# Four layers on one core: up products in five and a half chunks, gate logits in column groups, the last stage's first weights loaded earlier and its rms scale stored per row

## What was changed

The third of 96 features of gate and up becomes a full chunk, 64 features of the gate and 64 of the up half (`G2`, `U2`), and a half chunk, the last 32 of each. The half chunk's 64 weight columns are used twice, for the first and for the second half of the tokens, with outputs on partitions 0 to 63 and 64 to 127. ScalarE and VectorE then do the third chunk in three parts. The same holds for the shared expert. The logits use a group of 32 output rows for each tile of 128 tokens in a block, and four full transposes turn them back. Selected rows carry their rms scale (1026 numbers), which GpSimd works out; the first eight weight chunks of the last stage are issued behind the third store of rows, and no sum of squares is taken there any more.

```diff
+HALF = P // 2
+TAIL = FI - 2 * P - HALF
+G2, U2 = slice(0, HALF), slice(HALF, P)
+def tail_rows(a):
+    return slice(a * HALF, a * HALF + TAIL), slice(a * HALF + TAIL, (a + 1) * HALF)
+def up_product(pe, out, tail_out, w, x, m, h, n):
+    lo = (2 * m + h) * P
+    for j in range(KT):
+        if (m, h) != (FM - 1, 1):
+            mm = pe.matmul(out, w[:, j, lo:lo + P], x[:, j, :], start=(j == 0), stop=(j == KT - 1))
+        else:
+            for a in range(2):
+                mm = pe.matmul(tail_out[a * HALF:(a + 1) * HALF, :], w[:, j, lo:lo + HALF],
+                               x[:, j, a * n // 2:(a + 1) * n // 2], start=(j == 0), stop=(j == KT - 1),
+                               skip_group_check=True)
+    return mm
...
 # gate logits
-        mm = pe.matmul(k.ps[0:NE, n, :], k.gate_w[:, j, :], k.x2nt[n][:, j, :], start=(j == 0), stop=(j == KT - 1))
+        for i in range(BT):
+            mm = pe.matmul(k.ps[i * SUB:(i + 1) * SUB, n, 0:P], k.gate_w[:, j, :], k.x2nt[n][:, j, i * P:(i + 1) * P],
+                           start=(j == 0), stop=(j == KT - 1), skip_group_check=True)
...
 # their transposes
-            for t in range(NT):
-                if t % BT == 0:
-                    pe.wait_ge(s["logits_out"], t // BT + 1)
-                mm = pe.transpose(ps[:, inner.bank(("logitsT",)), t * NE:(t + 1) * NE],
-                                  logit_rows[0:NE, t * P:(t + 1) * P], c(k, "ident")[0:NE, 0:NE])
+            for n in range(NB):
+                pe.wait_ge(s["logits_out"], n + 1)
+                mm = pe.transpose(ps[:, inner.bank(("logitsT",)), n * P:(n + 1) * P], logit_rows[:, n, :], c(k, "ident"))
...
 # the experts' up products
+                    b = ps[:, up_bank[p][m], :]
                     for h in range(2):
-                        for j in range(KT):
-                            lo = h * FI + m * P
-                            mm = pe.matmul(ps[0:FROWS[m], up_bank[p][m], h * CAP:(h + 1) * CAP],
-                                           w[:, j, lo:lo + FROWS[m]], k.xet[p][:, j, :],
-                                           start=(j == 0), stop=(j == KT - 1))
+                        mm = up_product(pe, b[:, h * CAP:(h + 1) * CAP], b[:, CAP:CAP + CAP // 2], w, k.xet[p], m, h, CAP)
...
 # ScalarE, third chunk of an expert
+                act.activation(k.silu_e[p][U2, FM - 1, :], b[G2, 0:CAP], ACT.Silu)
+                tail, tails = b[:, CAP:CAP + CAP // 2], (k.silu_e[p][:, FM - 1, :], k.he[p][:, FM - 1, :])
+                for a in range(2):
+                    gate, up = tail_rows(a)
+                    ins = act.activation(tails[a][up, 0:CAP // 2], tail[gate, :], ACT.Silu)
...
 # VectorE, third chunk of an expert
+                dve.tensor_tensor(k.he[p][0:HALF, FM - 1, :], b[U2, 0:CAP], k.silu_e[p][U2, FM - 1, :], ALU.mult)
+                for a in range(2):
+                    _, up = tail_rows(a)
+                    ins = dve.tensor_tensor(k.he[p][HALF:HALF + TAIL, FM - 1, a * CAP // 2:(a + 1) * CAP // 2], tail[up, :],
+                                            tails[a][up, 0:CAP // 2], ALU.mult)
...
 # SyncE, selection
                 sp.wait_ge(s["score_out"], (n + 1) * BT)
+                sp.wait_ge(s["rms_out"], n + 1)
                 sp.dma_start(k.kept.rearrange("(t p) d -> p t d", p=P)[:, n * BT:(n + 1) * BT, :],
                              rows[:, n * BT:(n + 1) * BT, :]).then_inc(k.rows_stored, 16)
+                if n == NB - 2:
+                    sp.wait_ge(s["out_t"], NB * KT)
+                    sp.wait_ge(s["kvo_out"], KT)
+                    for i in range(SLOTS):
+                        sp.dma_start(k.xnt[:, i * CH:(i + 1) * CH], io["chunks"][i]).then_inc(k.chunk_in[i], 16)
...
 # GpSimd, selection
+                    rms = rows[:, (n - 1) * BT:n * BT, 2 * D + 1]
+                    pool.wait_ge(s["ln_rstd"], n)
+                    pool_done(pool, pool.tensor_tensor(mean_square, mv[:, :, 1], rstd, ALU.mult))
+                    pool_done(pool, pool.tensor_tensor(mean_square, mean_square, rstd, ALU.mult))
+                    pool_done(pool, pool.tensor_scalar(mean_square, mean_square, 1.0, 1e-6, ALU.mult, ALU.add))
+                    pool.tensor_tensor(rms, mean_square, c(k, "neghalf")[:, 0:BT], ALU.pow).then_inc(s["rms_out"], 1)
...
 # VectorE, last stage
-            square_mean(lambda j: hidden_of(sel, j), s["rms_in"])
-            dve.wait_ge(s["rms_out"], 1)
             for j in range(ST):
-                ins = dve.tensor_scalar(xs[:, j, :], hidden_of(sel, j), rstd[:, j:j + 1], None, ALU.mult)
+                ins = dve.tensor_scalar(xs[:, j, :], hidden_of(sel, j), sel[:, j, 2 * D + 1:ROW], None, ALU.mult)
```

More of the change, by code:

```diff
@@ L35 @@
 FFT = FF // P
-ROW = 2 * D + 1
+ROW = 2 * D + 2
 _AT = {}
@@ L262, in gated_linear_attention @@
     stats2, mv2, rstd2, ve2, shift2 = tiny(BT, 6), tiny(BT, 2), tiny(BT), tiny(BT), tiny(BT)
-    assert put.at <= k.arena_size - KT * NE
+    assert put.at <= k.arena_size - KT * SUB
     cq, ck, own, pre = c(k, "cq"), c(k, "ck"), c(k, "own"), c(k, "pre")
@@ L776, in shared_up @@
         inner.free(pe, (what, n, m))
-        for j in range(KT):
-            lo = h * FI + m * P
-            mm = pe.matmul(k.ps[0:FROWS[m], inner.bank((what, n, m)), :], up[:, j, lo:lo + FROWS[m]],
-                           k.x2nt[n][:, j, :], start=(j == 0), stop=(j == KT - 1))
-        mm.then_inc(inner.filled, 1)
+        b = k.ps[:, inner.bank((what, n, m)), :]
+        up_product(pe, b, b[:, 0:BW // 2], up, k.x2nt[n], m, h, BW).then_inc(inner.filled, 1)
 def shared_down(k, pe, outer, n, i, h_out, q):
@@ L800, in shared_silu @@
     inner.full(act, ("g", n, m))
[L801 to L805, removed]
+    g, silu = k.ps[:, inner.bank(("g", n, m)), :], k.silu_shared[q % 2]
+    if m < FM - 1:
+        act.activation(silu, g, ACT.Silu).then_inc(s["silu_out"], 1)
+        act.wait_ge(s["silu_out"], q + 1)
+        act.sem_inc(inner.empty(("g", n, m)), 1)
+        return
+    act.activation(silu[U2, :], g[G2, :], ACT.Silu)
+    inner.full(act, ("u", n, m))
+    b = k.ps[:, inner.bank(("u", n, m)), :]
+    tails = silu, k.h_shared[n % 2][:, m, :]
+    for a in range(2):
+        gate, up = tail_rows(a)
+        ins = act.activation(tails[a][up, 0:BW // 2], b[gate, 0:BW // 2], ACT.Silu)
+    ins.then_inc(s["silu_out"], 1)
 def shared_hidden(k, dve, inner, n, m, s, q):
-    r = FROWS[m]
+    h, silu = k.h_shared[n % 2][:, m, :], k.silu_shared[q % 2]
     inner.full(dve, ("u", n, m))
     dve.wait_ge(s["silu_out"], q + 1)
-    dve.tensor_tensor(k.h_shared[n % 2][0:r, m, :], k.ps[0:r, inner.bank(("u", n, m)), :],
-                      k.silu_shared[q % 2][0:r, :], ALU.mult).then_inc(s["h_out"], 1)
+    b = k.ps[:, inner.bank(("u", n, m)), :]
+    if m < FM - 1:
+        dve.tensor_tensor(h, b, silu, ALU.mult).then_inc(s["h_out"], 1)
+        dve.wait_ge(s["h_out"], q + 1)
+        dve.sem_inc(inner.empty(("u", n, m)), 1)
+        return
+    dve.tensor_tensor(h[0:HALF, :], k.ps[U2, inner.bank(("g", n, m)), :], silu[U2, :], ALU.mult)
+    tails = silu, h
+    for a in range(2):
+        _, up = tail_rows(a)
+        half = slice(a * BW // 2, (a + 1) * BW // 2)
+        ins = dve.tensor_tensor(h[HALF:HALF + TAIL, half], b[up, 0:BW // 2], tails[a][up, 0:BW // 2], ALU.mult)
+    ins.then_inc(s["h_out"], 1)
     dve.wait_ge(s["h_out"], q + 1)
-    dve.sem_inc(inner.empty(("u", n, m)), 1)
+    for what in "gu":
+        dve.sem_inc(inner.empty((what, n, m)), 1)
 def shared_add(k, dve, outer, n, i):
@@ L829, in route_and_shared @@
     put = Place(k.arena, k.routing_at, k.arena_size)
-    logit_rows, gate_b = put(T), put(NE)
+    logit_rows, gate_b = put(NB, P), put(NE)
     E_ = NT * NE
@@ L972, in _ @@
             inner.full(dve, ("logitsT",))
-            dve.tensor_copy(x, ps[:, inner.bank(("logitsT",)), 0:E_]).then_inc(s["abs_in"], 1)
+            turned = ps[:, inner.bank(("logitsT",)), :].rearrange("p (t e) -> p t e", e=SUB)
+            dve.tensor_copy(te(x), turned[:, :, 0:NE]).then_inc(s["abs_in"], 1)
             dve.wait_ge(s["abs_in"], 1)
@@ L1131, in silu @@
                         act.wait_ge(s["h_out"], FM * (e - 2) + m + 1)
-                    r = FROWS[m]
-                    act.activation(k.silu_e[p][0:r, m, :], ps[0:r, up_bank[p][m], 0:CAP],
-                                   ACT.Silu).then_inc(s["silu_out"], 1)
+                    b = ps[:, up_bank[p][m], :]
+                    if m < FM - 1:
+                        act.activation(k.silu_e[p][:, m, :], b[:, 0:CAP], ACT.Silu).then_inc(s["silu_out"], 1)
+                act.activation(k.silu_e[p][U2, FM - 1, :], b[G2, 0:CAP], ACT.Silu)
+                tail, tails = b[:, CAP:CAP + CAP // 2], (k.silu_e[p][:, FM - 1, :], k.he[p][:, FM - 1, :])
+                for a in range(2):
+                    gate, up = tail_rows(a)
+                    ins = act.activation(tails[a][up, 0:CAP // 2], tail[gate, :], ACT.Silu)
+                ins.then_inc(s["silu_out"], 1)
```

(37 more changed lines are left out.)

14 lines of the change are left out of this document (1 added, 13 removed).

## What the kernel has to compute

```python
# first feed-forward layer: x is layernorm(x), T = 2048, D = 512, E = 16, K = 2, I = 352, CAP = 256
logits = xt @ gate_w.T                                  # (T, 16)
scores = sqrt(softplus(logits))
idx = top_k(scores + gate_b, 2)
# each expert takes its first 256 tokens into buf (E, CAP, D)
g = einsum('ecd,eid->eci', buf, W1)
u = einsum('ecd,eid->eci', buf, W3)
out = einsum('eci,edi->ecd', silu(g) * u, W2)
shared = (silu(xt @ Ws1.T) * (xt @ Ws3.T)) @ Ws2.T      # all tokens
return y + shared                                       # y: the pairs weighted and summed
...
# last feed-forward layer: h is layernorm(x)
scores = h @ w_router
idx = sort(top_k(scores, 256))                          # 256 tokens
x = h[idx]
hn = x * rsqrt(mean(x * x) + 1e-6) * ln1_w              # rms norm
# q, k, v of hn, rotary, causal attention, wo, a gated mlp; mixed with x by sigmoid(score)
output = h.at[idx].set(gated)
```

## The kernel as it stood

| | |
|---|---|
| median of 3 runs | 1171.5 us (1168.76 to 1175.6) |
| profiled execution | 1171.88 us, span 1170.1 us |
| granted TensorE clock, mean | 0.957 |
| PE busy | 1058.6 us (90%), 3644 instructions |
| PEld busy | 612.5 us |
| DVE, ACT, POOL busy | 467.1, 286.7, 235.3 us |
| DMA | 134.38 MB |

### Profiler output for the unedited kernel

The page is one execution under the profiler, slowest core; times in us unless marked ns, Lnnn a source line. Parts: engine busy times, 40 slices in busy tenths (PEclk is TensorE's granted clock), DMA queues, the critical chain, the costliest instruction groups (busy, mean ns, idle before and its releaser), DMA issues. The chain is left out here.

```text
span 1170.1 us, 10302 instructions
## 1 busy us (share of the span) xinstructions
PE 1058.6 (90%) x3644; PEld 612.5 (52%) x3644; DVE 467.1 (40%) x944; ACT 286.7 (25%) x567; POOL 235.3 (20%) x266
## 2 busy tenths in 40 slices
PE   6799899999979999999989999997987349898998
PEld 3444444444456677777634444443333238774775
DVE  5585765355121111111033432203677826663000
ACT  2215233430001111111111112114753512443000
POOL 2112111002710000000027456422364410000000
PEclk9799999999989999999999999999999569999999
DMA  9600000211576666676243102000042364232440
GB/s 356 272 1 0 1 1 1 91 62 45 201 223 204 221 200 206 218 225 207 63 153 108 56 16 73 0 1 10 0 180 108 144 225 144 90 108 73 135 152 18
DMA packets 52851, 134.38 MB, mean 115 GB/s; under 512 B 5392, under 2 KB 21904, under 8 KB 49984
## 3 DMA queue, kind: packets, MB, share of 16 engines
q1 hardware_dynamic: 42640, 106.91, 27.5%
q0 software_dynamic: 5664, 18.35, 4.6%
q10 hardware_dynamic: 4496, 8.46, 1.9%
HBM read 95.69 MB, written 38.28 MB: 114 GB/s over the span
## 5 line engine op out<-in xcount | busy, mean ns | idle before, releaser
L1092 PE MATMUL ps<-arena 128*128 128x256 f32 (+1 forms) x768 | 171.0, 383 | 8.2 <-DVE arena L1162 8.2
L1092 PEld LDWEIGHTS ps<-arena 128*128 128x128 f32 (+1 forms) x768 | 140.8, 183 | 42.2 <-issue 15.8
L2087 PE MATMUL ps<-arena,xnt 128*128 128x256 f32 x448 | 101.7, 384 | 4.0 <-DVE arena L2244 2.8
L1174 DVE TENSOR_TENSOR arena<-ps,arena 128x256 f32<-128x256 f32 (+1 forms) x48 | 20.3, 423 | 204.2 <-ACT arena L1133 204.2
L2087 PEld LDWEIGHTS ps<-arena,xnt 128*128 128x128 f32 x448 | 85.6, 192 | 20.0 <-issue 5.8
L1211 POOL DMA_INDIRECT arena<-expert_out,small x32 | 34.1, 1066 | 279.9 <-DMA expert_out<-arena 270.9
L1107 PE MATMUL ps<-arena 128*128 128x512 f32 (+1 forms) x192 | 85.1, 592 | 0.0
L779 PE MATMUL ps<-xnt,arena 128*128 128x512 f32 (+1 forms) x192 | 83.5, 593 | 0.0
L1685 PE MATMUL ps<-arena 128*128 128x512 f32 x128 | 64.0, 644 | 13.1 <-DVE rows L1729 9.8
L461 PE MATMUL ps<-arena,xnt 128*128 128x512 f32 x128 | 58.3, 600 | 2.1 <-DVE arena L660 2.0
L1133 ACT ACTIVATE arena<-ps 128x256 f32<-128x256 f32 (+1 forms) x48 | 18.4, 383 | 169.0 <-PE ps L1092 169.0
(11 more groups left out here) (311 smaller groups left out, 1448.4 us busy)
## 6 DMA issues: line engine op xcount, KB each, us to landing
xnt<-in_chunks_dram SPq DMA_DIRECT2D x48, 512.0 KB, 3.5
arena<-in_w_expert_dram SPq DMA_DIRECT2D x16, 1408.0 KB, 6.1
arena<-in_w_expert_dram SPq DMA_DIRECT2D x16, 768.0 KB, 5.3
rows_kept<-rows SPq DMA_DIRECT2D x4, 2050.0 KB, 6.8
expert_in<-arena SPq DMA_DIRECT2D x1, 8192.0 KB, 33.9
arena<-expert_in SPq DMA_DIRECT2D x64, 128.0 KB, 6.6
expert_out<-arena ACTq DMA_DIRECT2D x16, 512.0 KB, 6.6
out_dram<-arena SPq DMA_DIRECT2D x16, 256.0 KB, 2.0
```

The costliest lines, as they stand in the source:

```text
L1092: mm = pe.matmul(ps[0:FROWS[m], up_bank[p][m], h * CAP:(h + 1) * CAP], w[:, j, lo:lo + FROWS[m]], k.xet[p][:, j, :], start=(j == 0), stop= ...
L2087: mm = pe.matmul(bank((what, i))[:, hh * SEL:(hh + 1) * SEL], chunk(what, i)[:, j, hh * P:(hh + 1) * P], ht[:, j, :], start=(j == 0), stop ...
```

## On the chip

Faster: a run takes 1.7% less time than it did.

The changed kernel takes 1152.56 us (median of 4 runs, 1150.29 to 1154.04) against 1170.89 us for the kernel before: ratio 0.9832, 95% interval 0.9808 to 0.9856, 18 us faster. The profiled execution has a span of 1150.3 us (1170.1 before) and a mean granted clock of 0.954 (0.957).

What follows compares the result with a forecast made beforehand. The prediction took TensorE as the limit where most of the change acts, and the routing chain ahead of the first expert. Its terms, 13 + 1.7 + 3 + 6 = 23.7 us off 1171.5, gave 1148 us, range 1135 to 1162.

Steps and rivals of the forecast that it cites:

- Bounded by TensorE in the experts, side by side: Experts' up products: TensorE is the limit, and column groups overlap, as the state update's 0.16 us against 0.44 showed.
- The experts, 13 us forecast: Experts' up products: the 57.9 us third becomes 28.9 plus 14.5 us, saving up to 14.5, counted as 13 us.
- The last block of the shared expert, 1.7 us forecast: Shared expert's up products: 7 us goes, but only the last block's share behind the experts, about 1.7 us, counts.
- The routing, 3 us forecast: Chain ahead of the first expert: logits from 14.1 to perhaps 8 to 10 us, more VectorE operations, 3 us net.
- the 8.2 us wait of TensorE: Ahead of the first expert: TensorE already waits 8.2 us for its rows and would only wait longer.
- The last stage, 6 us forecast: Last stage: gather from 9.07 to perhaps 5.5 us and the 2.58 us before the scaling gone, together 6 us.
- the step that the moved loads, and the work for the scale, have slack in the selection: Selection stage: the moved loads fall into a stage that waits on VectorE and have slack before the gather.
- The other side, slower at 1178 us if the groups did not overlap: Experts: halves not overlapping, 0.14 us or more per 128-column instruction, VectorE delaying routing: about 1178 us; chance of slower 0.03.

Runs made afterwards that it cites:

- the late loads: The changed kernel with the first eight weight chunks of the last stage issued at that stage's start, as before; 1153.41 us, ratio 0.9845.

## Afterwards

### Why the time came out as it did, and what the prediction had right and wrong

The prediction was 1148 us with a range of 1135 to 1162; the kernel took 1152.56 us. The total was near, but of its four terms one was far too low and the other three too high: 3 us forecast and 10.9 measured for the routing, against 20.7 forecast and 9.7 measured for the rest. That these cancelled was luck.

**The main cause.** Column groups of TensorE that run side by side: in the gate logits they bring the routing, and through it the first expert, 10 us ahead, and in the experts' up products they save 9.3 us. With the gate logits alone put back the kernel took 1161.28 us, 8.7 us more; with the up products alone in chunks of 128, 128 and 96 it took 1159.3 us, 6.7 us more; with only the last stage's parts changed it took 1170.91 us, no different from the kernel before (ratio 0.9993, 0.9972 to 1.0013). That it is the groups and nothing else of the half chunk was shown by putting both of its token halves into one group, with as many instructions and columns: 1169.85 us, with 16 instructions in 1.89 us instead of 1.02. For the logits no run kept the four parts and put them into one group; there the groups are told from the traces, 14.1 us before and 4.1 us after for as many columns.

**Bounded by TensorE in the experts, side by side: right.** The forecast took from the state update's products, 0.16 us per 512 columns where the logits needed 0.44, that groups overlap, and they do. The Trainium skill, "TensorE: Matmul & The Clock Gate", Part 3 on packing small matmuls, states the same and gives 2.38 times for three groups of 32 columns. The traces agree that the groups run side by side: the logits in four groups of 32 went from 14.1 to 4.1 us, 3.4 times, and the half chunk in two groups of 64 from 1.89 to 1.02 us, 1.85 times.

**The experts, 13 us forecast: too high, 9.3 us measured (257.94 to 248.65 us for the stage).** The size of the term failed, not the mechanism. An expert went from 15.52 to 15.01 us, where the forecast meant 0.81. The bare step of a product of 256 columns in the timeline is 10.36 / 48 = 0.216 us, not the 0.226 of the group's busy time, which also holds the slower first two experts, so a third is 3.45 us and its replacement at best 8 x 0.216 + 16 x 0.054 = 2.59: 0.86 us saved. Of that 0.16 went as the half chunk took 1.02 for 0.86 us, 0.10 in the full chunks (40 in 8.73 us, 8.63 at the old step) and 0.10 in the down products (5.26 for 5.16 us). The last two come with the 64-wide half chunk: with its halves in one group they were there too, and with chunks of 128, 128 and 96 the down products took 5.16 us again. The Trainium skill, "TensorEngine Tiling (Array Packing)", Tiling Modes, says that a change of tiling mode drains TensorE; these 0.1 us would fit that, but no run here changed the mode alone. Sixteen times 0.51 us is 8.2 us; the remaining 1.1 us come from the first two experts, whose up products follow TensorE's wait at a lowered clock: 23.53 us before and 21.21 after, with a granted clock of 0.75 and 0.86 over the first 11 us. Each kernel here with the half chunk in two groups took 21.1 to 21.3 us for them, each other one 23.5 to 23.9. Why less was lost there stays open.

**The last block of the shared expert, 1.7 us forecast: wrong, a loss of 0.3 us.** Its up products did end sooner (12.28 us for 13.73). But VectorE was combining expert rows by then, and the last gated products stand behind those in its program: they started at 590.37 (609.72 before), 19.35 us earlier, just as far as the experts had moved and no more. They now are three operations that take 1.56 us from the first start to the last end, for 0.67 in one; TensorE waited 5.20 us for 3.01, and behind that wait the granted clock was 0.81 for 12.3 us, between the two levels of 1.2 and 2.4 GHz (1.00 in that stretch before), so that the same 20 down products took 11.15 us for 8.86. The longer wait alone does not explain the clock: with both token halves in one group TensorE waited 3.23 us there, and the clock was 0.78 (11.64 us for the 20 products); with chunks of 128, 128 and 96 it waited 3.11 us, and the clock was 1.00 (8.86 us). What lowers it stays open. The kernel before lost its clock a little later, in the next transposes (0.90 over 17.2 us), which gives 1.7 us back.

**The routing, 3 us forecast: far too low, 10.9 us measured.** The chain, logits to VectorE to GpSimd's scatter to the first expert, was named rightly as what decides, and the 8.2 us wait of TensorE did stay (9.1). Two steps failed. The logits were put at 8 to 10 us and took 4.1, and with this and the larger transposes VectorE had its logits 10.2 us sooner (6.36 for 16.60 us behind the last normalised rows). And the added small operations of VectorE were charged to the chain, but they lie in time in which VectorE waited for TensorE or are paid for by its shorter products: behind the copy the chain takes 101.34 us after (323.88 - 222.54) and 101.99 before (333.88 - 231.89). All 10.2 us arrived at the experts.

**The last stage, 6 us forecast: wrong, 0.7 us.** Its own gain was sized nearly right: from the start of the gather to the first product of weights 11.87 us for 17.08, 2.65 from the gather (6.42 for 9.07 us) and 2.56 from the scale that needs no more work. The gather had been put at 5.5 us. What failed is the step that the moved loads, and the work for the scale, have slack in the selection. Two things took it back. First, SyncE issues 4 MB of weights ahead of the last eight stores of base rows (the sums that are stored as output for every token); GpSimd has two buffers for these, waited 10.68 us for the last pair, and the stage ends on them: 9.40 us from the selection's last products to the gather for 6.03. With the loads at the last stage's start it was 6.04 us again, and with the loads behind the base rows' stores 6.03, with 1153.41 and 1149.2 us. Second, GpSimd's four small operations for the scale (0.43, 0.20, 0.19 and 1.01 us the first time) put off the two products of 128x512 elements that follow them on GpSimd. These now run from 826.44 to 829.39, beside VectorE's first two score operations (a row times the router's weights, summed); before, they had ended at 846.26, as the first of those began. The first two score operations, before and after:

```profile
846.08 0.72 DVE L1763 CUSTOM_DVE_ANT_0 arena<-rows,arena 128x512 f32<-128x512 f32 x1 [2.29 <-ACT rows L1582]
846.96 0.69 DVE L1763 CUSTOM_DVE_ANT_0 arena<-rows,arena 128x512 f32<-128x512 f32 x1
```

```profile
827.11 1.15 DVE L1830 CUSTOM_DVE_ANT_0 arena<-rows,arena 128x512 f32<-128x512 f32 x1 [2.27 <-ACT rows L1647]
828.41 1.53 DVE L1830 CUSTOM_DVE_ANT_0 arena<-rows,arena 128x512 f32<-128x512 f32 x1
```

The other two of the four take 0.69 us in either kernel. TensorE waits for what VectorE does behind them, 2.06 us at 832.29 for 0.81 at 850.00 before, and is 1.1 us later there, counted from the stage's first product (34.79 us for 33.65). All seven changed kernels have this (34.79 to 35.12). No run took the four operations out. When the last block's products were done the lag was 2.1 us (at 888.76 for 905.53), with a granted clock of 0.59 for 0.70 in that block's last products; then 0.9 us came back, by the traces because GpSimd, held up by the stores, ran less beside VectorE there. That is the 1.2 us of the selection up to its last products. For the same reason the loads behind the stores gain less than it seems: they win 2.6 us behind the selection's last products and lose 1.9 us ahead of them, and 1149.2 us cannot be told from 1152.56.

**The other side, slower at 1178 us if the groups did not overlap:** putting both token halves into one group tested it for the experts, with 0.118 us per 128-column instruction (1.89 us for 16) where the forecast had 0.14 or more. The experts' stage took 5.5 us longer than in the kernel before (263.45 for 257.94), and the whole 1169.85 us, as the logits' gain stayed.

The ledger in the traces: 10.9 (routing) + 9.3 (experts) - 0.3 (last block) - 0.1 (linear attention) - 1.2 (selection up to its last products) - 3.4 (stores) + 5.2 (last stage) + 0.3 (rest) = 20.7 us, less 0.9 us by which this execution began its logits later, is the 19.8 us between the spans.

### What to carry to other kernels

A product with few output rows cost its whole stream of columns here (0.44 us for 512 with 16 output rows as with 96); if the stream is cut into parts with an output group of their own each, float32 products here ran 3.4 times as fast in four groups and 1.85 times in two, and the gain arrived whole where the product heads a chain on another engine (10.2 us). Before a load is moved ahead, look at what it passes in its queue and at who waits for that: the same eight loads put a stage's end off by 3.4 us ahead of eight small stores and not at all behind them. Then ask what the engine that is no longer held up will run beside: here it slowed VectorE, and 0.7 us of the gain were left in the trace. Price a step from starts in the timeline, not from a group's busy time by count, and for an operation added to an engine ask whether it waits there anyway.

### What the runs showed of the hardware that was not expected

Weight loads of 32 columns lasted 0.106 to 0.110 us each and were started every 0.026 us (96 in 2.56 us), so about four were under way at once, beside products of 128 columns.

VectorE's score operation on 128x512 elements took 0.69 us alone and 1.15 to 1.83 us (at 893.01 in the changed kernel) beside operations of the same size on GpSimd, and a small one 1.15 us for 0.17; GpSimd's took longer too (two in 2.95 us for 2.51).

With a 64-wide half chunk ahead of them, the twelve 128-wide down products that followed took about 0.1 us longer (5.26 for 5.16 us), in two groups as in one.

The stores of rows to DRAM got slower with 1026 numbers in a row instead of 1025: median 11.0 us to landing for four of them with the late loads, 6.8 us before, at nearly the same size. The transfers by queue show it, first of the kernel before (830 to 925 us), then of the one with the late loads (810 to 910 us):

```profile
rows_kept<-rows SPq DMA_DIRECT2D x4, 2050.0 KB, 6.8
```

```profile
rows_kept<-rows SPq DMA_DIRECT2D x4, 2052.0 KB, 11.0
```

Why stays open: no run changed the row's length alone. It did not lie on the path with the late loads, since GpSimd still waited 9.1 us at the stage's end.
